# A third place for the value rows, writes ahead of reads, a later gelu table, and unused products on TensorE

## The chip, the cores and the metric

The kernel runs on one core of a Trainium2 chip. The metric is the device time of one execution in microseconds (us); a version is judged by the median of its runs.

## What is computed

Four sequences of 512 tokens, width 128, go through a cross attention, a quantised feed-forward net, a second cross attention, and six layers of windowed attention, each with a feed-forward net of its own. Cut to what matters here:

```
# x (4,512,128), ctx (4,77,128), mask all true
x = x + softmax(LN(x) Wq . (ctx Wk) / 8) (ctx Wv) Wo + bo        # 16 heads of 64
x = x + bitlinear(gelu(bitlinear(LN(x), W1, b1)), W2, b2)         # ternary weights, 8-bit rows
x = x + softmax(LN(x) . ctx / sqrt(128)) ctx                      # no weights
for l in range(6):                                                # windows of 32 tokens
    x = x' + local_attention(rotate(l2norm(q)), rotate(l2norm(k)), v) Wo[l]
    x = x + (a * gelu(gate)) W2[l] + b2[l]
```

## The kernel before, in words

The program has two blocks with a barrier between them. `first_layers` does the first three layers, `local_layers` the six windowed ones; the rows of the activations stay in SBUF throughout.

**The first block.** The 2048 rows are 8 units of two tiles of 128 rows. It is a software pipeline written out by hand: each engine has a list `work(run)`, and `all_units` (line 264) goes through 16 steps; `run(behind, job)` does `job` for unit `step - behind`, if there is such a unit. So in step s the first attention works on the units s to s-3, the quantised net on s-4 to s-6, the second attention on s-7, s-8. Steps 0 to 3 fill the pipeline, from step 8 on no new unit comes in, and in the last steps only the back part of the list is left. Each engine does its list in order, and every job waits on semaphores of the engines that feed it.

Before any unit passes, the heads' weights are folded. The attention's values are multiplied with `Wo` head by head: for each of the four sequences b, TensorE (PE) makes four banks of products (`values_through_wo`, line 802; it sits after the scores of tile 1 in PE's list), ScalarE (ACT) takes each bank out into `vw_rows` (`take_out`, line 619), and SyncE (SP) writes the 77 x 16 x 128 rows to DRAM (`vw_flat`, line 289) and reads them back in another layout (`vw`, lines 291 and 292). `vw_rows` has two places. ACT waits with sequence 2 until the write of sequence 0 has landed, and with sequence 3 until that of sequence 1 has. SP waits for the landing of each write, then issues its two reads, and only then goes on to the next sequence's write. After the value products PE transposes the ternary weights `w1q`, `w2q` (line 809) into two banks that the last value products held, and then goes on with the scores (`c_score`, lines 830 and 831) and, in `c_output` (line 857), multiplies the probabilities with `vw`.

ScalarE has one table of functions loaded at a time. `use_gelu` asks for the one with gelu, `use_exp` for the one with exp and ln; where a function is not in the table that is loaded, a load (`ACT_TABLE_LOAD`) stands ahead of it. The list has `run(5, use_exp)` at its head and `run(1, use_gelu)` ahead of `run(4, t_gelus, 0)`. `root` (lines 658 to 662) gives ln and exp for the inverse deviations; VectorE (DVE) needs them in `refine` (line 491).

**The local block.** 48 halves (6 layers x 4 sequences x 2 halves of 256 rows) go through a pipeline 5 deep in the same style. PE's `project` (line 1638) makes eight banks of q and k (j = 0 to 3 for two tiles) and four of v; ACT squares and copies them, DVE sums and scales, GpSimd (POOL) rotates them (lines 1220 to 1228, six operations for each tile), PE turns them (`turn_qk`, line 1655), and scores, softmax, weighing and the feed-forward net follow. `open_scores` (line 1645) makes two products, once, ahead of the first `turn_qk`, so that the score banks can be accumulated into.

Of the kernel before, what the change touches and what calls it, by code (L numbers as in the profile page):

```python
# [14 lines left out]
B, S, D = 4, 512, 128  # L15
# [68 lines left out]
def first_layers(nc, x_sb, ident, w, a):  # L84
# [18 lines left out]
    with ExitStack() as ctx:  # L103
# [24 lines left out]
        amat = sb("amat", [P, B, HEADS, M])  # L128
        vw_rows = sb("vw_rows", [M, 2, HEADS, D])
        vw = sb("vw", [P, B, CHUNKS, D])  # L130
# [53 lines left out]
        rows_set, made, act_out, dve_out = sem("rows_set"), sem("made"), sem("act_out"), sem("dve_out")  # L184
        vw_flat_out = sem("vw_flat_out")
        vw_moved = [sem("vw_moved_%d" % b) for b in range(B)]
# [77 lines left out]
        def all_units(work):  # L264

            for step in range(UNITS + DEEP - 1):
                def run(behind, job, *args):
                    if 0 <= step - behind < UNITS:
                        job(step - behind, *args)
                work(run)  # L270

# [3 lines left out]
        def _(sp):  # L275
# [10 lines left out]
            for b in range(B):  # L286
                for e in range(E_VW + NQ * b, E_VW + NQ * (b + 1)):
                    product_out(sp, e)
                sp.dma_start(vw_flat[b].rearrange("(h m) d -> m h d", m=M), vw_rows[:, b % 2, :, :]).then_inc(vw_flat_out, 16)
                sp.wait_ge(vw_flat_out, 16 * b + 16)  # L290
                sp.dma_start(vw[:, b, 0:CHUNKS - 1, :], vw_flat[b, 0:HM - LAST, :].rearrange("(c p) d -> p c d", p=P)).then_inc(vw_moved[b], 16)
                sp.dma_start(vw[0:LAST, b, CHUNKS - 1, :], vw_flat[b, HM - LAST:HM, :]).then_inc(vw_moved[b], 16)
# [297 lines left out]
        def _(act):  # L590
# [3 lines left out]
            def take_out(e):  # L594
# [11 lines left out]
                elif e < E_WS:  # L606
                    dst, src = amat[:, :, e - E_A, :], bank[:, 0:B * M].rearrange("p (b m) -> p b m", b=B)
                elif e < E_VW:
                    dst, src = vT[:, e - E_V, :], bank[:, 0:B * M]
                elif e >= E_W:  # L610
                    dst = w1T[:, :] if e == E_W else w2T[:, :, :].rearrange("p c d -> p (c d)")
                    src = bank.bitcast(BF16)[:, 0:H]
                else:
                    b, g = divmod(e - E_VW, NQ)
                    h0 = 8 * (g // 2) + g % 2
                    if b >= 2:
                        act.wait_ge(vw_flat_out, 16 * (b - 1))
                    dst, src = vw_rows[:, b % 2, h0:h0 + 7:2, :], bank[0:M, :].rearrange("p (h n) -> p h n", h=4)
                act.activation(dst, src, ACT.Copy, scale=s).then_inc(act_out, 1)
# [88 lines left out]
            def work(run):  # L708
# [15 lines left out]
                run(7, root, "l")  # L724
                run(1, use_gelu)
                run(4, t_gelus, 0)
# [11 lines left out]
        def _(pe):  # L738
# [206 lines left out]

            all_units(work)


def local_layers(nc, x_sb, ident, shared, a, out):
# [7 lines left out]
    with ExitStack() as ctx:  # L957
# [668 lines left out]
        @block.tensor  # L1626
        def _(pe):
            def project(l, b, u, t, j):

                h = half(l, b, u)  # L1630
                if j in (0, 4):
# [7 lines left out]
                          start=True, stop=True).then_inc(proj_made if j < 4 else values_projected[t], 1)  # L1639

            def open_scores():

                pe.wait_ge(set_done, SET)
                for par in range(2):
                    last = pe.matmul(ps[:, PB_S + par, :], ident_bf[:, :], wmask[:, 0, :, :].rearrange("p w j -> p (w j)"), start=True, stop=True)
                last.then_inc(scores_open, 1)

            def turn_qk(l, b, u, t, g):
                T = 2 * half(l, b, u) + t
                if T == 0 and g == 0:  # L1650
                    open_scores()
                pe.wait_ge(rotated, T + 1)
# [263 lines left out]
```

## Time and profile before

| what | value |
|---|---|
| runs | 1923.43, 1926.45, 1927.55 us (median 1926.45) |
| profiled execution | 1921.45 us, span of its instructions 1919.6 us |
| mean granted clock of TensorE | 0.968 of full |
| busy | PE 94%, ACT 80%, POOL 80%, DVE 73% |
| first block | 0 to 260.3 us of the span |
| local block | 260.3 to 1919.6 us |

The 1.85 us between the profiled execution's time and its span lie around the first and the last instruction. The granted clock is a share of 2.4 GHz; 0.50 is the lower of its two levels, 1.2 GHz. A busy PE says that a product is under way, not that it runs at full clock.

### The profile page before, as it was taken

The page shows a single profiled execution, that of the slowest core. Times are in us where ns is not written, and L with a number is a line of the kernel's source. Part 1 is how long each engine was busy: PE and PEld are TensorE (multiplying, and loading weights), DVE is VectorE, ACT ScalarE, POOL GpSimd, SP SyncE. Part 2 cuts the span into 40 slices and gives each one's busy share as a digit, 9 for nine tenths or more (in the row PEclk, how much of TensorE's full clock was granted, in tenths as well). Part 3 has the DMA queues.
Part 4 walks back from the last instruction along what each step waited for, and adds up shares of the span by engine and source line. Part 5 has one row for each costly group of instructions (what it writes and reads, how often), then busy time and mean ns, then how long its engine had stood idle before and what let it go on. Part 6 is the DMA issues. An engine that isn't in the chain of part 4 may idle for free. (4 is left out here: it accounts for less than half of the span.)

```text
span 1919.6 us, 78096 instructions
## 1 busy us (share of the span) xinstructions
PE 1804.1 (94%) x31832; PEld 1271.3 (66%) x31832; DVE 1403.3 (73%) x3018; ACT 1542.2 (80%) x3093; POOL 1526.5 (80%) x795
## 2 busy tenths in 40 slices
PE   7899657999999999999999999999999999999996
PEld 5566423667677766677676767677776777666765
DVE  3579545777777777777777777777777777777764
ACT  5567646888888888888888888888888888888873
POOL 2379859988888887988888888889887888878840
PEclk8889768999999999999999999999999999999998
DMA  3600000010103010012101031110121010210101
GB/s 98 183 1 1 1 23 21 25 45 22 45 25 97 24 45 25 22 44 80 45 22 44 25 89 32 38 32 22 44 80 45 22 45 25 55 34 25 44 25 44
DMA packets 50212, 79.90 MB, mean 42 GB/s; under 512 B 13212, under 2 KB 35534, under 8 KB 49102
## 3 DMA queue, kind: packets, MB, share of 16 engines
q1 hardware_dynamic: 49181, 73.95, 13.9%
q8 instruction: 257, 4.21, 0.9%
q10 hardware_dynamic: 528, 1.05, 0.2%
q14 instruction: 86, 0.70, 0.1%
q0 software_dynamic: 160, 0.00, 0.0%
HBM read 23.48 MB, written 3.57 MB: 14 GB/s over the span
## 5 line engine op out<-in xcount | busy, mean ns | idle before, releaser
L1220 POOL TENSOR_TENSOR rot<-raw,tab 128x1024 f32<-128x1024 f32 x192 | 453.2, 2360 | 190.3 <-DVE raw L1301 135.6
L1638 PE MATMUL ps_l<-wqkv,xT 128*128 128x512 f32 x1152 | 580.4, 607 | 8.9 <-ACT raw L1473 4.6
L1222 POOL TENSOR_TENSOR raw<-raw,tab 128x1024 f32<-128x1024 f32 x192 | 453.8, 2363 | 15.1
L1272 DVE TENSOR_REDUCE ps_l<-sq 128x8 f32<-128x512 f32 x384 | 263.2, 691 | 112.0 <-ACT sq L1467 111.5
L1467 ACT ACTIVATE sq<-ps_l 128x512 f32<-128x512 f32 x384 | 230.6, 601 | 51.7 <-PE ps_l L1638 47.9
L1638 PEld LDWEIGHTS ps_l<-wqkv,xT 128*128 128x128 f32 x1152 | 192.2, 193 | 100.3 <-issue 48.5
L1655 PE MATMUL ps_l<-ident,rot 128*128 128x128 f32 x1536 | 240.3, 280 | 17.7 <-POOL rot L1228 13.6
L1655 PEld LDWEIGHTS ps_l<-ident,rot 128*128 128x128 f32 x1536 | 178.2, 142 | 93.5 <-issue 59.6
L1473 ACT ACTIVATE raw<-ps_l 128x512 f32<-128x512 f32 x384 | 225.6, 601 | 12.4 <-POOL rot L1228 12.4
L1301 DVE TENSOR_TENSOR raw<-raw,ps_l 128x1024 f32<-128x1024 f32 x192 | 229.6, 1217 | 5.4
L1227 POOL TENSOR_TENSOR rot<-rot,raw 128x1024 f32<-128x1024 f32 x96 | 226.6, 2361 | 7.5
L1228 POOL TENSOR_TENSOR rot<-rot,raw 128x1024 f32<-128x1024 f32 x96 | 227.3, 2368 | 0.0
L1675 PEld LDWEIGHTS ps_l<-kT_l,qT 64*32 64x32 f32 x12288 | 135.5, 105 | 80.5 <-issue 80.5
L1675 PE MATMUL ps_l<-kT_l,qT 64*32 64x64 f32 x12288 | 170.4, 224 | 14.9 <-issue 14.5
L1535 ACT ACTIVATE oT<-ps_l 128x512 f32<-128x512 f32 x192 | 115.2, 600 | 79.5 <-PE ps_l L1727 76.9
L1736 PE MATMUL ps_l<-oT,lwo 128*128 128x256 f32 x768 | 173.9, 379 | 1.5 <-ACT qT L1509 0.8
L1736 PEld LDWEIGHTS ps_l<-oT,lwo 128*128 128x128 f32 x768 | 145.7, 190 | 40.9 <-issue 22.6
L1711 PE MATMUL ps_l<-v_l,prT_l 64*32 64x65 f32 x6144 | 165.7, 224 | 0.0
L1711 PE MATMUL ps_l<-vs,prT_l 64*32 64x65 f32 x6144 | 161.2, 225 | 0.4 <-issue 0.4
L1711 PEld LDWEIGHTS ps_l<-v_l,prT_l 64*32 64x32 f32 x6144 | 134.1, 105 | 32.4 <-issue 32.4
L1778 PE MATMUL ps_l<-xc,lw 128*128 128x256 f32 (+1 forms) x576 | 150.1, 385 | 0.9 <-ACT xc L1552 0.9
L1318 DVE TENSOR_REDUCE mx_l<-ps_l 128x8 f32<-128x512 f32 x192 | 131.4, 684 | 23.5 <-PE ps_l L1675 23.5
(222 smaller groups left out, 3473.2 us busy)
## 6 DMA issues: line engine op xcount, KB each, us to landing
vs<-v_l SPq DMA_DIRECT2D x48, 390.0 KB, 4.0
vs<-v_l SPq DMA_DIRECT2D x120, 130.0 KB, 3.3
vs<-v_l SPq DMA_DIRECT2D x48, 260.0 KB, 4.1
wqkv<-in_wqkv SPq DMA_DIRECT2D x6, 1536.0 KB, 7.6
lwo<-in_lwo SPq DMA_DIRECT2D x48, 64.0 KB
vw_flat<-vw_rows SPq DMA_DIRECT2D x4, 616.0 KB
vw<-vw_flat SPq DMA_DIRECT2D x4, 576.0 KB, 4.2
lw<-in_w SPq DMA_DIRECT2D x6, 341.0 KB
```

The source lines that it names most:

```text
L1220: pool.tensor_tensor(w, r, tab[:, u, 2 * k, t:t + 1, :].broadcast_to([P, HEADS, DH]), ALU.mult).then_inc(rot_step, 1)
L1222: pool.tensor_tensor(r, r, tab[:, u, 2 * k + 1, t:t + 1, :].broadcast_to([P, HEADS, DH]), ALU.mult).then_inc(rot_step, 1)
L1227: pool.tensor_tensor(w[:, :, 0, :], w[:, :, 0, :], r[:, :, 1, :], ALU.add)
L1228: pool.tensor_tensor(w[:, :, 1, :], w[:, :, 1, :], r[:, :, 0, :], ALU.add).then_inc(rotated, 1)
L1272: dve.tensor_reduce(n2[:, t, 8 * j:8 * j + 8], sq[:, i % NSQ, :].rearrange("p (h d) -> p h d", d=DH), X_AXIS, ALU.add).then_inc(n2_done, 1)
L1301: dve.tensor_tensor(r, r, inverse, ALU.mult).then_inc(scaled, 1)
L1467: act.activation(sq[:, i % NSQ, :], ring("project", t, j), ACT.Square).then_inc(sq_ready, 1)
L1638: pe.matmul(ring("project", t, j), xT[:, b, c0:c0 + P], w, start=True, stop=True).then_inc(proj_made if j < 4 else values_projected[t], 1)
L1655: last = pe.transpose(ring("qk", t, g)[:, c * P:(c + 1) * P], rot[:, t, (4 * g + c) * P:(4 * g + c + 1) * P], ident[:, :])
L1675: last = pe.matmul(ps[WIN * g:WIN * g + WIN, PB_S + par, c:c + 64], qT[rows, u, 4 * g2 + j, WIN * w:WIN * w + WIN], kT[rows, u, 4 * g2 + j ...
L1711: last = pe.matmul(ps[WIN * g:WIN * g + WIN, PB_O + xy, j * DV:(j + 1) * DV], prT[rows, s % 2, j, WIN * g:WIN * g + WIN], places[xy][g][ro ...
L1736: last = pe.matmul(ring("project_out")[:, 0:HALF], wo[:, c, :], oT[:, c, :], start=(c == 0), stop=(c == PAIRS - 1))
```

## The change

Four edits, three of them in the first block.

1. `vw_rows` has three places, and only sequence 3 waits, for the write of sequence 0. SP issues all four writes as their rows come, then waits for each in turn and issues the reads. Each write has a semaphore of its own.
2. `use_gelu` stands at the same place of ACT's list, but for the unit 4 behind, not 1: it runs in steps 4 to 11 in place of 1 to 8.
3. From step 10 on, PE makes two unused products of 128x128 by 128x512 in bf16, into a bank that nobody reads, after each of its jobs.
4. In the local block `open_scores` moves ahead to behind the fourth projection, and an unused product follows each q and k projection of the first two halves but for the first tile's (12 products in all).

```diff
-        vw_rows = sb("vw_rows", [M, 2, HEADS, D])
+        vw_rows = sb("vw_rows", [M, 3, HEADS, D])
...
-                sp.dma_start(vw_flat[b].rearrange("(h m) d -> m h d", m=M), vw_rows[:, b % 2, :, :]).then_inc(vw_flat_out, 16)
-                sp.wait_ge(vw_flat_out, 16 * b + 16)
+                sp.dma_start(vw_flat[b].rearrange("(h m) d -> m h d", m=M), vw_rows[:, b % 3, :, :]).then_inc(vw_flat_out[b], 16)
+            for b in range(B):
+                sp.wait_ge(vw_flat_out[b], 16)
                 sp.dma_start(vw[:, b, 0:CHUNKS - 1, :], vw_flat[b, 0:HM - LAST, :].rearrange("(c p) d -> p c d", p=P)).then_inc(vw_moved[b], 16)
...
-                    if b >= 2:
-                        act.wait_ge(vw_flat_out, 16 * (b - 1))
+                    if b == 3:
+                        act.wait_ge(vw_flat_out[0], 16)
...
-                run(1, use_gelu)
+                run(4, use_gelu)
                 run(4, t_gelus, 0)
...
+            def keep_busy(units):
+
+                pe.wait_ge(c_shifted, 2 * TILES)
+                for _ in range(2):
+                    pe.matmul(ps[:, 0, :], ident_bf[:, :], w1T[:, :], start=True, stop=True)
+
+            def work_and_fill(run):
+                def run_and_fill(behind, job, *args):
+                    unit = run(behind, job, *args)
+                    if unit is not None and unit + behind > UNITS + 1:
+                        keep_busy(unit)
+                work(run_and_fill)
+
+            all_units(work_and_fill)
...
+                if h == 0 and t == 0 and j == 3:
+                    open_scores()
+                if h < 2 and j < 4 and h + t > 0:
+                    pe.matmul(ps[:, PB_O, :], ident_bf[:, :], wmask[:, 0, :, :].rearrange("p w j -> p (w j)"), start=True, stop=True)
```

**SP's queue, the value rows.** Before, and behind it the changed kernel:

```order
L289 DMA vw_flat<-vw_rows 77x16x128
L291 DMA vw<-vw_flat 128x9x128
L292 DMA vw<-vw_flat 80x128
L289 DMA vw_flat<-vw_rows 77x16x128
L291 DMA vw<-vw_flat 128x9x128
L292 DMA vw<-vw_flat 80x128
```

```order
L290 DMA vw_flat<-vw_rows 77x16x128 x4
L293 DMA vw<-vw_flat 128x9x128
L294 DMA vw<-vw_flat 80x128
L293 DMA vw<-vw_flat 128x9x128
L294 DMA vw<-vw_flat 80x128
```

All four writes now stand ahead of the first read; the constants for the local block stay behind the last read.

**ScalarE, step 4 of the first block** (xqT is the quantised net's input, ln_y and ln_h are the roots, hid_f the hidden rows). Before, and behind it the changed kernel:

```order
L667 ACTIVATE xqT<-ps_f 128x256
L658 ACT_TABLE_LOAD
L658 ACTIVATE ln_y_t<-ln_mv_t,eps 128x2
L660 ACT_TABLE_LOAD
L660 ACTIVATE ln_y_t<-ln_y_t 128x2
L662 ACTIVATE ln_h_t<-ln_y_t 128x2
L641 ACTIVATE pr_c<-pr_c 128x1232
L670 ACT_TABLE_LOAD
```

```order
L669 ACTIVATE xqT<-ps_f 128x256
L660 ACTIVATE ln_y_t<-ln_mv_t,eps 128x2
L662 ACTIVATE ln_y_t<-ln_y_t 128x2
L664 ACTIVATE ln_h_t<-ln_y_t 128x2
L643 ACTIVATE pr_c<-pr_c 128x1232
L672 ACT_TABLE_LOAD
```

Two loads ahead of the roots are gone; in steps 1 to 4 there are ten fewer in all, and none is added later.

**TensorE, from step 10 of the first block** (w2T with hqT is the second layer, xnT_x the second attention's scores, vw the first attention's output). Before, and behind it the changed kernel:

```order
L882 MATMUL ps_f<-w2T,hqT 128x128 x4
L895 MATMUL ps_f<-ctxT_scaled,xnT_x 128x77 x2
L857 MATMUL ps_f<-vw,early 128x128 x10
L903 MATMUL ps_f<-ident,pr_x 77x128 x2
L875 MATMUL ps_f<-ident,hid_f 128x128 x4
```

```order
L884 MATMUL ps_f<-w2T,hqT 128x128 x4
L952 MATMUL ps_f<-w1T,ident_bf 128x512 x2
L897 MATMUL ps_f<-ctxT_scaled,xnT_x 128x77 x2
L952 MATMUL ps_f<-w1T,ident_bf 128x512 x2
L859 MATMUL ps_f<-vw,early 128x128 x10
L952 MATMUL ps_f<-w1T,ident_bf 128x512 x2
L905 MATMUL ps_f<-ident,pr_x 77x128 x2
L952 MATMUL ps_f<-w1T,ident_bf 128x512 x2
```

A pair stands behind each job, 45 pairs to the end of the block; the jobs' own order is as it was.

## Rows read from the trace of the kernel before

**Rows 1.** The page's first part: busy time and share of the span.

```profile
PE 1804.1 (94%) x31832; PEld 1271.3 (66%) x31832; DVE 1403.3 (73%) x3018; ACT 1542.2 (80%) x3093; POOL 1526.5 (80%) x795
```

**Rows 2.** Stretches: bounds, length, busy us of each engine, PE's clock, DMA share, GB/s.

```profile
57.90:65.50 7.60, 7.54 (x20) 3.33 (x21) 1.60 (x2) 2.34 (x5) 0.00 (x0) 0.50 0.59 175
107.30:117.60 10.30, 10.30 (x33) 6.75 (x33) 6.96 (x19) 3.63 (x5) 8.45 (x10) 0.51 0.00 0
129.00:203.90 74.90, 66.17 (x442) 49.27 (x441) 65.83 (x205) 52.91 (x118) 68.60 (x72) 1.00 0.00 1
203.90:240.00 36.10, 21.57 (x112) 16.62 (x111) 22.16 (x98) 22.14 (x58) 31.03 (x37) 0.63 0.00 1
240.00:260.00 20.00, 10.18 (x42) 7.30 (x40) 6.81 (x34) 8.62 (x33) 7.08 (x10) 0.50 0.00 1
285.00:318.00 33.00, 22.95 (x184) 11.87 (x184) 10.76 (x18) 16.40 (x34) 32.45 (x15) 0.69 0.00 0
```

**Rows 3.** Timeline of ScalarE: start, us, instruction, idle before it and releaser.

```profile
40.51 1.28 ACT L641 ACT_TABLE_LOAD   x1
41.81 1.23 ACT L641 ACTIVATE pr_c<-pr_c 128x1232 f32<-128x1232 f32 x1
42.94 3.96 ACT L619 ACTIVATE vw_rows<-ps_f 77x512 f32<-77x512 f32 x8
49.61 2.05 ACT L619 ACTIVATE vw_rows<-ps_f 77x512 f32<-77x512 f32 x4 [2.70 <-DMA vw_flat<-vw_rows]
57.22 2.05 ACT L619 ACTIVATE vw_rows<-ps_f 77x512 f32<-77x512 f32 x4 [5.57 <-DMA vw_flat<-vw_rows]
```

**Rows 4.** Timeline of VectorE: the shift of tile 1's scores, ahead of its exponentials.

```profile
40.43 0.80 DVE L452 TENSOR_TENSOR pr_c<-ps_f,mx_c 128x616 f32<-128x616 f32 x1
```

**Rows 5.** Timeline of SP's queue: the issues of the value rows.

```profile
45.06 0.31 SPq L289 DMA_DIRECT2D vw_flat<-vw_rows  x1
49.54 0.38 SPq L291 DMA_DIRECT2D vw<-vw_flat  x1
...
50.74 0.31 SPq L289 DMA_DIRECT2D vw_flat<-vw_rows  x1
```

**Rows 6.** Timeline of TensorE from the weights' transposes to the first output.

```profile
43.57 4.62 PE L802 MATMUL ps_f<-wo,vT 64*77 64x128 f32 x64 [1.47 <-ACT vw_rows L619]
...
57.96 0.58 PE L809 MATMUL ps_f<-ident_bf,w1q 128*128 128x128 bf16 x4 [5.10 <-ACT vw_rows L619]
...
58.96 0.43 PE L830 MATMUL ps_f<-mask_row,ones_bf 1*128 1x308 bf16 x1
...
60.65 0.43 PE L830 MATMUL ps_f<-mask_row,ones_bf 1*128 1x308 bf16 x1
...
66.43 0.30 PE L830 MATMUL ps_f<-mask_row,ones_bf 1*128 1x308 bf16 x1
...
67.38 0.30 PE L830 MATMUL ps_f<-mask_row,ones_bf 1*128 1x308 bf16 x1
...
71.00 2.39 PE L857 MATMUL ps_f<-vw,early 128*128 128x128 f32 x20
```

**Rows 7.** Timeline of ScalarE in step 4: the two loads ahead of the roots.

```profile
99.93 1.28 ACT L658 ACT_TABLE_LOAD   x1
...
101.54 1.28 ACT L660 ACT_TABLE_LOAD   x1
```

**Rows 8.** Timeline of VectorE in step 4: its wait for the roots.

```profile
103.31 0.17 DVE L491 SCALAR_TENSOR_TENSOR ps_f<-ps_f,ln_h_t 128x2 f32<-128x2 f32 x1 [3.46 <-ACT ln_h_t L662]
```

**Rows 9.** Timeline of TensorE in step 4: its wait for VectorE.

```profile
106.02 0.63 PE L846 MATMUL ps_f<-ident,pr_c 128*128 128x128 f32 x4 [1.74 <-DVE hid_f L515]
```

**Rows 10.** Timeline of TensorE: pairs of bf16 products of 128x512 at either clock.

```profile
214.06 1.06 PE L869 MATMUL ps_f<-w1T,xqT 128*128 128x512 bf16 x2
...
277.27 0.59 PE L1645 MATMUL ps_l<-wmask,ident_bf_l 128*128 128x512 bf16 x2
```

**Rows 11.** Timeline of GpSimd in the tail of the first block.

```profile
231.52 0.80 POOL L341 TENSOR_SCALAR ln_x_l<-x_sb,ln_mv_l,ln_r_l 128x128 f32<-128x128 f32 x1 [2.36 <-PE ps_f L815]
```

More of the change, by code:

```diff
@@ L184, in first_layers @@
         rows_set, made, act_out, dve_out = sem("rows_set"), sem("made"), sem("act_out"), sem("dve_out")
-        vw_flat_out = sem("vw_flat_out")
+        vw_flat_out = [sem("vw_flat_out_%d" % b) for b in range(B)]
         vw_moved = [sem("vw_moved_%d" % b) for b in range(B)]
@@ L269, in run @@
                         job(step - behind, *args)
+                        return step - behind
                 work(run)
@@ L615, in take_out @@
                     h0 = 8 * (g // 2) + g % 2
-                    if b >= 2:
-                        act.wait_ge(vw_flat_out, 16 * (b - 1))
-                    dst, src = vw_rows[:, b % 2, h0:h0 + 7:2, :], bank[0:M, :].rearrange("p (h n) -> p h n", h=4)
+                    if b == 3:
+                        act.wait_ge(vw_flat_out[0], 16)
+                    dst, src = vw_rows[:, b % 3, h0:h0 + 7:2, :], bank[0:M, :].rearrange("p (h n) -> p h n", h=4)
                 act.activation(dst, src, ACT.Copy, scale=s).then_inc(act_out, 1)
@@ L944, in work @@
                 run(8, l_turn)
-            all_units(work)
+            def keep_busy(units):
[9 more added lines that the diff above has]
+            all_units(work_and_fill)
 def local_layers(nc, x_sb, ident, shared, a, out):
@@ L1627, in _, with open_scores @@
         def _(pe):
+            def open_scores():
+                pe.wait_ge(set_done, SET)
+                for par in range(2):
+                    last = pe.matmul(ps[:, PB_S + par, :], ident_bf[:, :], wmask[:, 0, :, :].rearrange("p w j -> p (w j)"), start=True, stop=True)
+                last.then_inc(scores_open, 1)
             def project(l, b, u, t, j):
@@ L1639, in project @@
                           start=True, stop=True).then_inc(proj_made if j < 4 else values_projected[t], 1)
[L1641 to L1646, printed above, removed]
+                if h == 0 and t == 0 and j == 3:
+                    open_scores()
+                if h < 2 and j < 4 and h + t > 0:
+                    pe.matmul(ps[:, PB_O, :], ident_bf[:, :], wmask[:, 0, :, :].rearrange("p w j -> p (w j)"), start=True, stop=True)
             def turn_qk(l, b, u, t, g):
                 T = 2 * half(l, b, u) + t
-                if T == 0 and g == 0:
-                    open_scores()
                 pe.wait_ge(rotated, T + 1)
```

## The prediction
> **What bounds the kernel now.** The page first: PE is busy for 94% of the span and the others for 80% or less [rows 1]. That average is made by the local block, 1660 us of 1920, of which the change touches the first two halves only; its steady part keeps its time. So everything is decided in the first 345 us, and I read those by stretches and then by timelines [rows 2]. There are four regimes.
>
> - *The filling of the first block, up to about 129 us.* PE sets the pace: its list runs without a gap between 66 and 90 us, and GpSimd and VectorE wait for it. Two things break it. The value rows keep PE idle for 5.10 us ahead of the weights' transposes [rows 6], because ACT waits for landings, 2.70 and 5.57 us [rows 3]. And in step 4 ACT loads two tables ahead of the roots [rows 7], VectorE waits 3.46 us [rows 8], PE then 1.74 us [rows 9]. Behind each of these the granted clock is 0.50 for 7.6 us and 0.51 for 10.3 us, and PE is busy through both [rows 2]: there the low clock is paid in full.
> - *129 to 204 us.* The clock is 1.00, GpSimd busy for 68.6 of 74.9 us [rows 2]. It sets the pace; this stretch moves as a whole.
> - *The tail, 204 to 260 us.* Clock 0.63, then 0.50. GpSimd is busy for 31.0 of the first 36.1 us, PE for 21.6 [rows 2]; behind 240 us nobody is busy for long, and jobs follow one another from engine to engine.
> - *The filling of the local block.* From 285 to 318 us GpSimd is busy for 32.45 of 33 us while PE runs at 0.69 clock [rows 2]: the rotation sets the pace, not PE.
>
> **The change part by part.** The reference is the profiled execution's own 1921.45 us; the median of the runs is 5.0 us above it, and I carry that difference over.
>
> *Three places and writes ahead (edit 1).* ACT begins with the value rows at 42.94. The table load ahead goes, but the exponentials then wait for VectorE's shift, done at 40.43 + 0.80 = 41.23, against their start at 41.81 [rows 3, 4]: 0.5 us gained, not 2.6. So the rows of sequence 0 are out, and its write issued, at about 44.5 instead of 45.06, and it lands, after the 4.5 us that it took before (45.06 to 49.54) [rows 5], at 49.0. Sequences 1 and 2 need no wait. PE makes eight banks in 4.62 us, 0.58 each [rows 6]; twelve more from 43.1 end at 50.0, so ACT has taken sequence 2 out by 48.5 and starts with sequence 3 at 49.0, where it started at 57.22 [rows 3]. The weights' transposes started 0.74 us after that (57.96) [rows 3, 6], now at about 50.0 because PE is just done with the last bank. **Gain 8.0 us** at this point. Bounds: 8.2 if the landing alone decides, 6.3 if the write of sequence 0 takes the 6.5 us (50.74 to 57.22) that the one of sequence 1 took with reads beside it [rows 3, 5].
>
> PE's wait of 5.10 us shrinks to under 1 us, so what went before the low clock is gone. The four pairs of scores that follow took 1.69 us each (58.96 to 60.65) at the low clock and take 0.95 (66.43 to 67.38) at full [rows 6]: 4 x 0.74 = **3.0 us**. Lower bound 0, if the clock falls all the same.
>
> The reads come later than before in the queue, and PE needs `vw` of sequence 0 at 71.00 - 11.0 = 60.0. The last write is issued at 49.0 + 2.05 + 0.2 = 51.3, the first read at 51.7. With the 4.5 us that a landing took alone [rows 5], it is there at 56 to 57: 3 us to spare, at no cost. That cover is thin (rival A).
>
> *Later gelu table (edit 2).* Ten loads of 1.28 us go, 12.8 us of ACT. Most lie beside PE's work. The two in step 4 don't: without them the roots are ready 2.6 us sooner, VectorE starts at 100.8, and the bank that PE waits for at 104.3 is free at 103.7. PE's 1.74 us go [rows 9], and with them the low clock behind: 10.3 us of PE's work at 0.51 are 5.2 us at full clock, so 5.1 us are saved [rows 2]. **Together 6.8 us.** Bounds: 1.7 without the clock, 7.5 with two PE waits of 0.3 and 0.4 us on ACT. Next in line in this step is VectorE, and PE itself. The Trainium skill (ScalarE: Activation LUTs, What ACT_TABLE_LOAD costs) puts a switch at about 2.66 us, since a drain of 1.38 us comes on top of the load. Here the exponentials start at 41.81, right at the end of the load that started at 40.51 [rows 3]: no drain shows. By the page ACT would gain 26.6 us, not 12.8, and the sum would be the same, since either is more than the 1.74 us that PE waits.
>
> *Unused products in the tail (edit 3).* 45 pairs. At full clock a pair takes 0.59 us to its end, at the low one 1.06 [rows 10], and holds PE for some 0.43 or 0.85. PE's list is in order, so a job that is ready while a pair runs waits for it. Take the stretch behind which GpSimd waits 2.36 us for PE at 231.52 [rows 11]: six jobs lie between. At full clock the pairs add about as much there as the jobs lose, so up to 240 us I take 0, with GpSimd as cover; if the clock stays low the cover is gone (rival C). From 240 on, half of the 10.18 us of PE work at 0.50 is 5.1 us [rows 2], the most that can be won; about half of it lies in waits' shadow, and pairs take back some: **1.0 us** gained. From below: 4 us lost, if each of some five jobs in line waits 0.85 us.
>
> *Unused products and `open_scores` in the local block (edit 4).* Twelve products, 0.21 or 0.43 us each, 2.6 to 5.1 us of PE, beside a GpSimd that is busy for 32.45 of 33 us [rows 2]: 0. Bounds: 2 us won if PE's clock is higher when PE takes over from GpSimd after 318 us, 3 us lost if the last seven, at 0.43, all delay it.
>
> Sum: 8.0 + 3.0 + 6.8 + 1.0 = 18.8 us. 1921.45 - 18.8 = 1902.7 for a profiled execution, 1926.45 - 18.8 = **1907.6** for the median.
>
> **The rivals.**
>
> *A. The values come late.* The reads stand behind four writes. If the last write takes 6.5 us as above and the read 4.5 more [rows 3, 5], `vw` is there at 62.3 and PE waits 2.3 us; with a clock that falls behind it, as it did behind 1.74 us [rows 2, 9], 5 us more. Total 1914.9. Against it: the read that shared the engines before was itself the competitor, and now the first three writes are over by then. The Trainium skill (DMA: Bandwidth & Descriptors, Queues, rings and completion order) says that each DMA engine takes a queue's descriptors in ring order, so a read can't pass the writes ahead of it. [...]
>
> *B. Step 4 keeps its stall.* VectorE or the bank order takes the place of the tables, or another wait of some 2 us lets the clock fall. The 6.8 us stay: 1914.4. For it: VectorE is busy for 65.8 of 74.9 us soon after [rows 2].
>
> *C. Slower: the pairs run at the low clock.* Then 45 x 0.85 = 38.3 us of them stand in PE's list from 204 to 260 us. With the jobs, 21.6 + 10.2 us of which some 5 ran at full clock before [rows 2] and take 5 us more, that is 75 us where there were 56, and the last jobs' waits on other engines, some 5 us, still come on top: 24 us lost, and 3 in the local block. 1907.6 + 1.0 + 27 = 1935. It decides where the pairs at the low clock don't bring it up. Against it: in both low stretches in which PE was busy throughout the clock rose again within 10.3 us [rows 2].
>
> *D. The change doesn't do what it says.* The clock falls in the tail in spite of the pairs, but comes back at times: 3 us lost there rather than 1 won, 1911.6.
>
> **How the numbers follow.** Forecast 0.60, A 0.12, B 0.12, C 0.06, D 0.10. The range reaches down to 1900, where the tail gives most of its 5.1 us and the waits of 0.7 us go too, and with A, B and D up to 1917; C and both of A and B together stay outside. About 0.2% (3.9 us) is what a measurement of this kernel can tell from no change. The forecast, A, B and D all lie 9 us or more below 1926.45: 0.94, of which I leave 0.01 for their worst sums. Faster 0.93; of C 0.04 are slower, and 0.03 within.
>
> **What would show it.** In the changed profile: ACT takes out sequence 3 from about 49 us with at most one wait; the first product with `vw` stands at 60, 11 us sooner, with no wait on a DMA (A if there is one); the clock is 1.00 from 50 to 115 us; the roots of step 4 follow without a load, and the first product of the next step stands 18 us sooner (B if 11). The clock between 204 and 250 us is near 1.00 (D if about 0.7, C if 0.5 with PE busy throughout), the barrier comes at 260.3 - 18.8 = 241.5 us, and the rotation starts 11 us behind it. If the barrier comes 18 us or more sooner and the end doesn't, the local estimate was wrong; if PE's list moves up by less than 7 us at the weights' transposes, the landing of the first write was.

## The result and the profile after

The changed kernel takes 1909.1 us (median of six runs, 1903.25 to 1916.02), against 1925.8 us for the kernel before in the same session: 0.9914 of it, 95% interval 0.9893 to 0.9934, and 16.7 us less by the medians. It was measured twice more: 1905.3 us, ratio 0.9894 [0.9876, 0.9912], and 1911.3 us, ratio 0.9917 [0.9897, 0.9936]. The median of its 18 runs is 1907.4 us. The profiled execution took 1910.22 us with a span of 1908.4.

**One correction for phase first.** In the set-up, before anything that the change touches, TensorE's granted clock is low for a while, a mean of 0.69 from 22 to 38 us before and of 0.68 after, but where in this stretch it is low differs between executions. So tile 1's first score product, which stands ahead of the value rows, starts at 35.48 us before and at 37.35 after, 1.9 us that the change has nothing to do with. I call that start **s**, and read marks as "s + so much". Before:

```profile
35.48 0.30 PE L830 MATMUL ps_f<-mask_row,ones_bf 1*128 1x308 bf16 x1
```

ScalarE's timeline after answers to [rows 3]:

```profile
43.13 1.23 ACT L643 ACTIVATE pr_c<-pr_c 128x1232 f32<-128x1232 f32 x1 [2.06 <-DVE pr_c L454]
44.27 5.90 ACT L621 ACTIVATE vw_rows<-ps_f 77x512 f32<-77x512 f32 x12
50.93 2.05 ACT L621 ACTIVATE vw_rows<-ps_f 77x512 f32<-77x512 f32 x4 [0.76 <-DMA vw_flat<-vw_rows]
```

Three sequences go out without a wait, and the fourth waits 0.76 us for the landing of the first write, where there were 2.70 and 5.57 us. Less s, it starts at 13.6; the prediction's 49.0 was 13.5.

SP's queue answers to [rows 5]. A row "x4" groups four issues and runs from the first one's start to the last one's end.

```profile
46.39 7.39 SPq L290 DMA_DIRECT2D vw_flat<-vw_rows  x4
53.82 3.11 SPq L293 DMA_DIRECT2D vw<-vw_flat  x1
```

The first read is issued 7.4 us behind the first write, and the issue itself takes 3.11 us where it took 0.38.

TensorE's timeline answers to [rows 6]:

```profile
37.35 0.30 PE L832 MATMUL ps_f<-mask_row,ones_bf 1*128 1x308 bf16 x1
...
44.90 6.64 PE L804 MATMUL ps_f<-wo,vT 64*77 64x128 f32 x96 [0.93 <-ACT vw_rows L621]
51.67 0.38 PE L811 MATMUL ps_f<-ident_bf,w1q 128*128 128x128 bf16 x4
...
52.47 0.30 PE L832 MATMUL ps_f<-mask_row,ones_bf 1*128 1x308 bf16 x1
...
53.42 0.30 PE L832 MATMUL ps_f<-mask_row,ones_bf 1*128 1x308 bf16 x1
...
62.21 2.47 PE L859 MATMUL ps_f<-vw,early 128*128 128x128 f32 x20 [0.78 <-issue]
```

The 5.10 us of idle time ahead of the weights' transposes are gone; they start at s + 14.3 where it was s + 22.5. Scores follow at a pitch of 0.95 us where it was 1.69. The first product with `vw` starts at s + 24.9 where it was s + 35.5. Ahead of it PE is idle for 0.78 us, for which the timeline names no releaser. The landings do: the second of the two reads of sequence 0 is issued at 56.97 us and lands 5.15 us later, at 62.12, and the product starts at 62.21. In all nine profiles with three places and the writes ahead of the reads the product starts 0.09 us behind that landing. So this is the wait on a DMA that the prediction named as the sign of its rival A, at 0.78 us.

Step 4, ScalarE and then TensorE, answers to [rows 7] and [rows 9]:

```profile
90.52 0.29 ACT L660 ACTIVATE ln_y_t<-ln_mv_t,eps 128x2 f32<-128x2 f32 x1
...
91.07 0.20 ACT L664 ACTIVATE ln_h_t<-ln_y_t 128x2 f32<-128x2 f32 x1
```

```profile
92.15 2.39 PE L859 MATMUL ps_f<-vw,early 128*128 128x128 f32 x20
94.38 1.04 PE L848 MATMUL ps_f<-ident,pr_c 128*128 128x128 f32 x8
```

The roots follow one another without a load, and the eight transposes of probabilities go through in one piece where PE had stopped for 1.74 us among them.

The stretches, to be held against [rows 2] (bounds, length, busy us of each engine, PE's clock, DMA share, GB/s):

```profile
50.00:58.00 8.00, 7.77 (x51) 4.44 (x49) 3.20 (x5) 3.78 (x8) 0.00 (x0) 1.00 0.80 233
88.00:98.00 10.00, 9.66 (x58) 6.63 (x57) 8.36 (x22) 6.39 (x13) 6.91 (x7) 1.00 0.01 2
98.00:110.00 12.00, 11.26 (x65) 7.71 (x66) 10.38 (x26) 6.96 (x15) 11.29 (x12) 1.00 0.01 1
110.00:185.00 75.00, 68.52 (x449) 51.37 (x448) 66.75 (x201) 53.48 (x117) 68.33 (x72) 0.98 0.00 1
185.00:220.00 35.00, 27.34 (x174) 17.76 (x173) 22.38 (x95) 24.33 (x60) 29.77 (x37) 0.95 0.01 2
220.00:243.00 23.00, 15.27 (x90) 8.86 (x90) 8.94 (x46) 10.10 (x37) 11.64 (x14) 1.00 0.00 0
267.00:300.00 33.00, 23.40 (x186) 12.22 (x187) 9.92 (x17) 16.21 (x33) 32.45 (x15) 0.69 0.00 0
```

Both low stretches of the filling are gone, the middle is as long as it was and as full of GpSimd, and the tail runs at 0.95 to 1.00 where it ran at 0.63 and 0.50. The pairs are seen in it, ahead of one of PE's own jobs here:

```profile
212.91 0.59 PE L952 MATMUL ps_f<-w1T,ident_bf 128*128 128x512 bf16 x2
213.35 0.38 PE L871 MATMUL ps_f<-w1T,xqT 128*128 128x512 bf16 x1
```

The end of it, from GpSimd's timeline (the row with `tab` is its first work behind the barrier, the one with `rot` the first rotation). Before, and behind it after:

```profile
260.60 3.37 POOL L1208 TENSOR_TENSOR tab<-tabs,gains 128x128 f32<-128x128 f32 x8 [1.87 <-POOLq L103]
271.45 2.35 POOL L1220 TENSOR_TENSOR rot<-raw,tab 128x1024 f32<-128x1024 f32 x1 [7.48 <-DVE raw L1301]
```

```profile
243.35 3.37 POOL L1223 TENSOR_TENSOR tab<-tabs,gains 128x128 f32<-128x128 f32 x8 [1.62 <-POOLq L103]
254.20 2.35 POOL L1235 TENSOR_TENSOR rot<-raw,tab 128x1024 f32<-128x1024 f32 x1 [7.48 <-DVE raw L1316]
```

Both are 17.25 us sooner, or 19.1 when s is taken off. The rotation starts 10.85 us behind the tables in both kernels. At the 189th of the 192 groups of rotations the lead is still 16.8 us (1817.75 to 1800.94), but at the end of the span it is 11.2 (1919.6 to 1908.4). The last 50 us lost 5.6 of it, and the windows say where. Before, and behind it after:

```profile
1870.00:1900.00 30.00, 23.59 (x544) 18.89 (x544) 13.90 (x35) 13.30 (x24) 0.00 (x0) 1.00 0.14 38
```

```profile
1870.00:1890.00 20.00, 15.61 (x176) 12.15 (x176) 5.11 (x13) 7.13 (x12) 0.00 (x0) 0.74 0.00 1
1890.00:1908.00 18.00, 9.64 (x56) 6.24 (x54) 7.55 (x19) 5.20 (x9) 0.00 (x0) 0.74 0.21 60
```

PE's longer idle times in the last 50 us are nearly the same (2.16, 1.62 and 2.04 us among them in both); the clock differs. The changed kernel in its second profile, whole_again, kept 1.00 in that place:

```profile
1867.00:1885.00 18.00, 12.66 (x184) 9.76 (x184) 6.31 (x19) 7.91 (x14) 0.00 (x0) 1.00 0.00 1
```

That execution took 1905.09 us, 5.1 less than the first profile, of which 1.8 were there at the barrier already. So a part of the spread between executions of one kernel, 1902.95 to 1916.02 over the 18, comes from where the clock falls at the end, and no single profile can price an edit of 3 us by its span. The marks of the first block serve better, once s is taken off: in the six profiles that have edits 1 and 2 and the 45 pairs as they are, the barrier stands between s + 205.6 and s + 206.7. But the kernel before has one profile, and fill_only, which is the same program up to step 10, shows that its marks move: the first product with `vw` stands at s + 37.6 there and at s + 35.5 in the kernel before. What is measured against that one profile is uncertain by some 2 us.

### The profile page after: what moved, and what is told of

It is laid out like the page before. It is cut to its first block and busy times, and to the rows that moved or that the text cites. A ratio compares the mean times of both kernels' runs of the same rounds, so it can differ in the third digit from the quotient of the medians.

```text
span 1908.4 us, 78286 instructions
## 1 busy us (share of the span) xinstructions
PE 1812.9 (95%) x31934; PEld 1274.1 (67%) x31934; DVE 1404.0 (74%) x3018; ACT 1529.4 (80%) x3083; POOL 1526.5 (80%) x795
```

## The experiments

Twelve runs in three sessions, each beside the kernel before on the same chip; two of them are the changed kernel again. The table has, for the profiled execution of each, s and three marks less s: the start of the weights' transposes, the first product with `vw`, and the barrier (the first `tab` row of GpSimd). Behind them stand the median of all runs and its ratio to the kernel before with its interval.

| kernel | s | transposes | first vw | barrier | median us | ratio |
|---|---|---|---|---|---|---|
| before | 35.48 | 22.5 | 35.5 | 225.1 | | |
| changed | 37.35 | 14.3 | 24.9 | 206.0 | 1909.1 | 0.9914 [0.9893, 0.9934] |
| rows_only | 37.35 | 15.2 | 25.3 | 212.1 | 1914.4 | 0.9949 [0.9930, 0.9969] |
| gelu_only | 35.73 | 21.8 | 36.8 | 218.8 | 1924.3 | 0.9994 [0.9979, 1.001] |
| rows_gelu | 35.98 | 14.3 | 24.8 | 208.0 | 1907.4 | 0.9916 [0.9898, 0.9935] |
| no_local | 35.39 | 14.3 | 24.6 | 205.7 | 1911.6 | 0.9932 [0.9909, 0.9955] |
| whole_again | 35.99 | 14.3 | 24.5 | 205.6 | 1905.3 | 0.9894 [0.9876, 0.9912] |
| end_fill | 36.62 | 14.3 | 24.9 | 206.7 | 1911.7 | 0.9912 [0.9892, 0.9931] |
| double_fill | 36.40 | 14.3 | 24.6 | 211.5 | 1918.5 | 0.9952 [0.9936, 0.9968] |
| fill_only | 37.35 | 22.5 | 37.6 | 222.7 | 1927.1 | 1.0005 [0.9991, 1.002] |
| whole_third | 36.83 | 14.3 | 24.8 | 206.7 | 1911.3 | 0.9917 [0.9897, 0.9936] |
| no_local_again | 37.15 | 14.3 | 24.9 | 206.1 | 1914.8 | 0.9930 [0.9912, 0.9949] |
| three_inorder | 36.13 | 14.3 | 23.9 | 206.3 | 1909.9 | 0.9914 [0.9899, 0.9929] |
| two_ahead | 36.75 | 18.4 | 27.7 | 209.9 | 1911.4 | 0.9927 [0.9907, 0.9947] |

### rows_only: edit 1 alone

The kernel before with three places and the writes ahead of the reads:

```diff
-        vw_rows = sb("vw_rows", [M, 2, HEADS, D])
+        vw_rows = sb("vw_rows", [M, 3, HEADS, D])
...
-                    if b >= 2:
-                        act.wait_ge(vw_flat_out, 16 * (b - 1))
+                    if b == 3:
+                        act.wait_ge(vw_flat_out[0], 16)
```

Expected: 

> Edit 1 alone (three places, four writes ahead of the reads). My theory: PE comes to the weights' transposes 8 us sooner and runs the four score pairs behind them at full clock, 11 us in all; the stall of step 4 and its low clock stay, so 1926 - 11 = 1915 (ratio 0.994). Rival (reads late behind four writes): PE waits for the values at the first output, 1918 or more. Rival (the first block is held by GpSimd anyway): under 5 us.

Measured: 1914.4 us, as expected. The barrier comes 13.0 us sooner than in the profile before, not 11.0. The surprise is step 4, which still has its loads (the second starts at 93.24) and its stall (ScalarE, then TensorE):

```profile
91.64 1.28 ACT L659 ACT_TABLE_LOAD   x1
92.93 0.30 ACT L659 ACTIVATE ln_y_t<-ln_mv_t,eps 128x2 f32<-128x2 f32 x1
```

```profile
97.71 0.63 PE L847 MATMUL ps_f<-ident,pr_c 128*128 128x128 f32 x4 [1.74 <-DVE hid_f L516]
```

```profile
97.00:103.00 6.00, 5.29 (x25) 3.11 (x26) 5.79 (x15) 4.26 (x8) 3.92 (x5) 1.00 0.00 0
```

The wait is the same 1.74 us to a hundredth, and behind it the clock is 1.00 where it was 0.51 [rows 2, 9]. So the stall alone doesn't bring the low clock. It would be easy to credit edit 1, as the first stall and the low clock behind it are gone. fill_only rules that out. Up to step 10 it is the kernel before, it has the first stall and the low clock behind it, it has the second stall of 1.74 us, and behind that one its clock is 1.00 all the same:

```profile
59.89 0.58 PE L810 MATMUL ps_f<-ident_bf,w1q 128*128 128x128 bf16 x4 [3.58 <-ACT vw_rows L620]
...
109.98 0.63 PE L847 MATMUL ps_f<-ident,pr_c 128*128 128x128 f32 x4 [1.74 <-DVE hid_f L516]
```

```profile
60.00:73.00 13.00, 13.00 (x38) 6.50 (x36) 5.59 (x7) 2.94 (x7) 1.89 (x1) 0.51 0.67 195
107.00:120.00 13.00, 10.77 (x62) 7.00 (x61) 12.32 (x28) 8.23 (x12) 9.74 (x12) 1.00 0.00 0
```

So whether the clock falls behind this stall differs between executions of the same instructions; what decides it stays open. The start of `c_output`, less s, shows what that does to the marks. The 5th tile's stands right ahead of the stall of step 4, the 14th tile's ahead of the tail:

| kernel | 1st tile | 5th tile | 7th tile | from 5th to 7th | 14th tile |
|---|---|---|---|---|---|
| before | 35.52 | 65.96 | 89.17 | 23.21 | 152.54 |
| fill_only | 37.60 | 68.05 | 87.25 | 19.20 | 150.62 |
| gelu_only | 36.84 | 66.70 | 84.02 | 17.32 | 147.39 |
| rows_only | 25.27 | 55.79 | 74.99 | 19.20 | 138.36 |
| rows_gelu | 24.78 | 54.72 | 72.03 | 17.31 | 135.41 |
| changed | 24.86 | 54.80 | 72.11 | 17.31 | 135.49 |

The stall costs 1.9 us (19.2 against 17.3), with edit 1 and without it, and the low clock behind it another 4.0 (23.2 against 19.2) where it comes. Ahead of the tail edit 1 is worth 14.2 us against the profile before and 12.3 against that of fill_only.

### gelu_only: edit 2 alone

```diff
-                run(1, use_gelu)
+                run(4, use_gelu)
```

Expected: 

> Edit 2 alone (ten table loads fewer). My theory: PE's wait in step 4 and the low clock behind it go, 6.8 us: 1919 (0.9965). Rival (the low clock has another cause, or the loads were hidden): 1.7 us or less, 1924 to 1926.

Measured: 1924.3 us, not told apart from the kernel before; the expected 1919 was missed. The barrier does come 6.3 us sooner than in the profile before. PE's wait in step 4 is gone, and the clock is 1.00 (100 to 112 us). But the low stretch behind the value rows is longer, 0.55 and 0.50 from 49 to 70 us where it had been 57.9 to 65.5:

```profile
49.00:57.00 8.00, 4.80 (x32) 4.42 (x32) 0.00 (x0) 2.27 (x5) 0.00 (x0) 0.55 0.55 161
57.00:70.00 13.00, 12.48 (x33) 6.03 (x34) 5.16 (x7) 3.39 (x7) 1.25 (x1) 0.50 0.65 191
```

The first product with `vw` comes 1.3 us later (s + 36.8 against s + 35.5). That is no price of edit 2, as fill_only has it at s + 37.6 without that edit. Ahead of the tail edit 2 is worth 5.2 us against the profile before and 3.2 against that of fill_only. Behind the barrier the profiled execution loses 3.2 us between the first rotation and the end of the span (1651.4 us against 1648.2).

### rows_gelu: edits 1 and 2

```diff
+        vw_rows = sb("vw_rows", [M, 3, HEADS, D])
...
+                run(4, use_gelu)
```

Expected: 

> Edits 1 and 2, no unused products at all. My theory: 11.0 + 6.8 = 17.8 us, 1908 (0.9908), within 2 us of the whole change (1909.1). Rival (the unused products carry a part): 1912 or more. Rival (they cost more than they give): 1906 or less.

Measured: 1907.4 us, as expected. The barrier comes 17.1 us sooner than in the profile before, less than 13.0 + 6.3 = 19.3. That isn't shown to be the edits' doing: ahead of the tail the two are worth 17.1 us together and 14.2 + 5.2 apart when the profile before is the measure, but 15.2 together and 12.3 + 3.2 apart when fill_only's is. The low clock of step 4, which was in the profile before and not in fill_only's, is in both the 13.0 and the 6.3. On top of edit 1 the later table is worth 3.0 us ahead of the tail (0.5 at the first product with `vw`, 0.6 up to the 5th tile, 1.9 for the stall) and 4.1 us at the barrier, where rows_only also had a low clock from 182 to 189 us. In the timed runs on one chip it is 7.0 us (1914.4 against 1907.4), with intervals that just overlap. The tail of the first block is at half clock:

```profile
204.00:244.00 40.00, 21.70 (x88) 16.04 (x88) 17.39 (x82) 19.61 (x64) 22.80 (x26) 0.50 0.00 1
```

### no_local and no_local_again: edits 1, 2 and 3

The changed kernel without what edit 4 adds; `open_scores` is back ahead of the first `turn_qk`.

```diff
-                if h == 0 and t == 0 and j == 3:
-                    open_scores()
-                if h < 2 and j < 4 and h + t > 0:
-                    pe.matmul(ps[:, PB_O, :], ident_bf[:, :], wmask[:, 0, :, :].rearrange("p w j -> p (w j)"), start=True, stop=True)
```

Expected of the first: 

> The whole change without the twelve products in the local block, open_scores back at its old place. My theory: the rotation on GpSimd sets the pace there, so it makes no difference, 1909 (0.9914). Rival (the products delay PE where it takes over): 3 us less, 1906. Rival (they hold the clock up): 2 us more, 1911.

Expected of the second: 

> Edits 1, 2 and the products of the first block's tail, without the twelve products and the early opening where the local block fills, once more beside the changed kernel on one chip. Theory (those are worth nothing, and the 1911.6 of the first time came from where the steady part happened to lose 5 us): within 2 us of the changed kernel. Rival (they keep the later halves from a slower course: in the three profiles without them that also have the tail's products the sixteenth rotation comes 2 us later against the first one): 4 to 6 us above the changed kernel, 1911 to 1913.

Measured: 1911.6 and 1914.8 us. The tail's products bring the barrier 2 us forward (208.0 to 205.7 and 206.1), but not the end. Against the changed kernel the second is 3.5 us slower on the same chip; the intervals overlap. Over all runs, each divided by the mean of the kernel before in its session, the mean is 0.9931 for these 12 and 0.9907 for the changed kernel's 18, a difference of 0.24% with 0.15% to either side (twice the standard error), some 4.6 us. That is the rival of that expectation, but the profiles don't show it as cleanly. The stretches from 28 us behind the first rotation on, of whole_third and then of no_local_again:

```profile
282.40:296.40 14.00, 10.40 (x155) 5.42 (x157) 3.90 (x7) 9.22 (x19) 13.76 (x7) 0.85 0.00 1
296.40:313.40 17.00, 13.02 (x198) 7.32 (x180) 12.70 (x19) 11.82 (x26) 16.77 (x8) 1.00 0.21 56
```

```profile
282.00:296.00 14.00, 10.02 (x32) 4.50 (x38) 3.90 (x7) 8.21 (x17) 13.76 (x7) 0.62 0.00 0
296.00:313.00 17.00, 14.26 (x297) 8.68 (x297) 9.93 (x16) 12.03 (x25) 14.80 (x8) 0.96 0.21 57
```

This is where the pace passes from GpSimd to PE. With the clock at 0.85 and 1.00 GpSimd is busy for 30.5 of 31 us; with 0.62 and 0.96, for 28.6. In this pair that is 4.4 us by the 17th rotation (118.8 against 123.2 us behind the first), and 7.0 by the 192nd. But whole_again, with the same twelve products, had 0.62 and 0.96 there too and reached the 17th at 121.7. And rows_gelu, with none, had 0.66 and 1.00 and reached it at 120.7. So that the twelve products act through the clock of this stretch isn't shown. That they matter shows in the whole block: from the first to the 192nd rotation it takes 1570.7 to 1572.5 us in the four profiles that have pairs in the tail but not the twelve products (no_local, no_local_again, end_fill, fill_only), and 1563.6 to 1569.9 us in the other ten, with both or with neither. So in these profiles what the pairs bring at the barrier is lost behind it where the twelve are missing, in a way that stays open.

### double_fill: four products instead of two behind each late job

```diff
-                for _ in range(2):
+                for _ in range(4):
```

Expected: 

> The changed kernel with four unused products behind each late job of the first block instead of two, 90 more in all. Theory (a pair costs PE some 0.43 us at full clock, 19 us in all, and is free while GpSimd sets the pace up to 240 us): doubling takes away what is left of PE's slack, so the barrier comes 1 to 6 us later against the fifth score product than in the changed kernel, the clock stays at 1.00 to the barrier, and the time is 1912. Rival (all of it lies in PE's waits): barrier and time unchanged, 1908. Rival C of the prediction in a weaker form (PE is the bound there already): 19 us later, 1927.

Measured: 1918.5 us, ratio 0.9952 against 0.9894 for the changed kernel on the same chip: 11 us slower (0.58% of 1927). The barrier is 5.9 us later than in whole_again (s + 211.5 against 205.6), at the upper end of what was expected, and the end loses another 5; the expected 1912 us was too low. The clock is not the cause; it is 1.00 from 181 us to the barrier. The tail in double_fill, and behind it in whole_again:

```profile
190.00:220.00 30.00, 29.43 (x178) 17.92 (x180) 16.23 (x69) 17.26 (x45) 22.60 (x27) 1.00 0.00 1
```

```profile
190.00:220.00 30.00, 22.98 (x137) 14.40 (x138) 17.79 (x79) 19.14 (x50) 25.45 (x29) 0.94 0.01 1
```

PE is busy for 29.4 of 30 us and has become the bound ahead of 220 us; with pairs it was busy for 23.0 and GpSimd for 25.5. GpSimd's longest wait for PE there is 4.31 us where it was 2.57. So the 45 pairs sit within PE's slack, and there is room for little more.

### fill_only: edit 3 alone

The kernel before, with `keep_busy` behind each late job as in the diff of the change.

```diff
+            all_units(work_and_fill)
```

Expected: 

> The kernel before with nothing but the unused products in the tail of its first block. Theory (they bring the clock back to 1.00 from 204 us on and win what the jobs behind 240 us lose at half clock, the 2 us by which the barrier moved when they were added to the other two edits): barrier 2 us sooner against the fifth score product, 1924. Rival (they matter only where PE is close to being the bound, so nothing here): barrier within 0.5 us, 1924 to 1926. Rival (the pairs delay jobs): 1927 or more.

Measured: 1927.1 us, ratio 1.0005; the expected 1924 was missed. The barrier comes 2.5 us sooner, of which 1.9 were there at the last scaling of probabilities (s + 159.6 against 161.5), ahead of the tail, so at most the small rest is the products'. At the end nothing is left. The run is worth more as something else: up to step 10 it is a second profile of the kernel before, and rows_only was read against it above.

### end_fill: unused products in front of PE's waits at the end

The kernel of no_local with unused bf16 products in the last two halves, for instance ahead of `turn_xn`:

```diff
+            def fill(h, place, n):
+                if h >= HALVES - 2:
+                    for _ in range(n):
+                        pe.matmul(place, ident_bf[:, :], wmask[:, 0, :, :].rearrange("p w j -> p (w j)"), start=True, stop=True)
...
+                fill(h, ring("xn"), 6)
```

Expected: 

> Edits 1, 2 and the products of the first block's tail, none where the local block fills, and in the last two halves of the local block unused bf16 products in front of PE's waits, each into the bank that the waiting job writes next. Theory (the end of the program loses 5 us where the clock falls there, and PE is idle in those waits anyway): the granted clock stays at 1.00 up to the last 20 us, the gain at the end is that of the barrier, 17 us, and the median is 1904, with runs that lie closer together than those of the change. Rival 1 (the products delay the jobs behind them): 1912 or more with the clock at 1.00. Rival 2 (the clock of the end doesn't depend on them): the same as the change, 1908.

Measured: 1911.7 us, ratio 0.9912; its runs spread from 1903.9 to 1916.9 as before. The profiled execution needs 88.4 us from the last group of rotations to the end, against 85.7 and 87.3 in no_local and no_local_again, from which it differs by these products and by the waits moved ahead of them, and 84.2 in whole_again. So the profile shows nothing won there, though the clock is high for longer:

```profile
1860.00:1880.00 20.00, 16.73 (x353) 12.18 (x356) 9.05 (x23) 7.19 (x14) 0.00 (x0) 0.93 0.19 51
1880.00:1895.00 15.00, 12.65 (x172) 9.21 (x152) 4.83 (x11) 4.73 (x8) 0.00 (x0) 0.98 0.01 1
```

The expected 1904 was wrong. The products raise the clock in that stretch; that they hold up the jobs behind them by as much is argued, and no run splits the two. The timed runs leave a small gain open: 0.9912 against 0.9932 and 0.9930, measured on other chips, with intervals that overlap.

### whole_again and whole_third: the changed kernel again

Expected of the first: 

> The changed kernel once more, on the chip and beside the runs of the three kernels that follow. Theory (the parts are worth 13 us for the value rows, 4 for the later table, 2 for the products in the tail of the first block, and 2 to 6 of them are lost at random where the clock falls in the last 55 us of the program): 1908, between 1904 and 1914, and in the profile the barrier 17 us or more ahead of the kernel before. Rival (the products in the local block cost some 3 us, since the local block of the first profile of the change was 6 us longer than before): 1911 or more, and the first rotation more than 10.9 us behind the first table product of GpSimd.

Expected of the second: 

> The changed kernel, for comparison with the next kernel on one chip. From the two measurements so far, 1909.1 and 1905.3: 1907, between 1904 and 1912.

Measured: 1905.3 and 1911.3 us, both as expected; the barrier stands at s + 205.6 and s + 206.7, and the rotation 10.8 us behind it.

### three_inorder and two_ahead: which half of edit 1 carries it

In three_inorder the reads stand behind each write's landing, ahead of the next write, as before the change:

```diff
-            for b in range(B):
                 sp.wait_ge(vw_flat_out[b], 16)
```

In two_ahead the four writes stand ahead of the reads, but there are two places:

```diff
-                    if b == 3:
-                        act.wait_ge(vw_flat_out[0], 16)
+                    if b >= 2:
+                        act.wait_ge(vw_flat_out[b - 2], 16)
```

Expected of three_inorder: 

> The changed kernel with its three places, but each sequence's reads issued right behind the landing of its write and ahead of the next write, as before the change. Theory (ScalarE waits for the landing of the first write only, so the order of the rest can't hold it, and the values of sequences 1 to 3 are needed late): the weights' transposes 14.3 us behind the fifth score product and the first product with the value rows 24.9 us behind it, as in the changed kernel, time 1907. Rival (the writes ahead of the reads carry a part of the 8 us): the weights' transposes 2 us or more later.

Expected of two_ahead: 

> The changed kernel with its writes ahead of its reads, but two places for the value rows instead of three: sequence 2 waits for the landing of write 0, sequence 3 for that of write 1. Theory (ScalarE then waits for two landings, the second issued some 2 us behind the first): sequence 3 starts 2 to 3 us later than with three places, the weights' transposes 16.5 us behind the fifth score product instead of 14.3, PE idle for 2 us ahead of them, and the clock behind decides what comes on top: 1910 if it stays, 1914 if it falls. Rival (the third place carries all of the gain): the weights' transposes 20 us or more behind it.

Measured: three_inorder reaches the weights' transposes at s + 14.3 like the changed kernel, and takes 1909.9 us. Its order of issues has the first read out before the second write, and PE has no wait ahead of `vw`:

```profile
45.17 0.31 SPq L290 DMA_DIRECT2D vw_flat<-vw_rows  x1
49.64 0.38 SPq L292 DMA_DIRECT2D vw<-vw_flat  x1
...
51.19 0.31 SPq L290 DMA_DIRECT2D vw_flat<-vw_rows  x1
```

```profile
60.04 2.39 PE L858 MATMUL ps_f<-vw,early 128*128 128x128 f32 x20
```

So the third place alone carries the gain, and writes ahead of reads give nothing on top; they even cost 0.5 to 1.0 us at the first product with `vw` (s + 23.9 against s + 24.5 to 24.9), which is not left at the barrier. The rows of sequence 0 have landed at s + 18.4 in three_inorder and at s + 24.8 in the changed kernel, where the product has to wait for them. The Trainium skill (DMA: Bandwidth & Descriptors, Queues, rings and completion order) has each DMA engine take a queue's descriptors in ring order, though a later one may finish its write before an earlier one. The traces are in line with that and don't prove it: the first read landed 6.87 us after the start of its issue behind four writes and 4.08 behind one, and nearly all of the difference is the issue itself, 3.11 against 0.38 us.

two_ahead lies between: transposes at s + 18.4, not 16.5 as expected, so with two places the order of the queue alone takes 4.1 of the 8.2 us. ScalarE waits only 0.59 us for the second landing. But PE, idle for 2.06 us, then needs 4.20 us for its last 32 value products. In the kernel before the same 32 took 2.61 us behind the same wait:

```profile
52.97 1.25 ACT L621 ACTIVATE vw_rows<-ps_f 77x512 f32<-77x512 f32 x2 [0.59 <-DMA vw_flat<-vw_rows]
```

```profile
50.25 2.61 PE L802 MATMUL ps_f<-wo,vT 64*77 64x128 f32 x32 [2.06 <-ACT vw_rows L619]
```

```profile
50.98 4.20 PE L804 MATMUL ps_f<-wo,vT 64*77 64x128 f32 x32 [2.06 <-ACT vw_rows L621]
```

```profile
50.98:55.18 4.20, 4.20 (x34) 4.04 (x35) 0.00 (x0) 3.17 (x6) 0.00 (x0) 0.59 0.59 172
```

The clock fell in the midst of them, to a mean of 0.59, where it was 1.00 before; that is 1.6 of the 1.9 us that were not expected. Behind them it is 1.00 again. It takes 1911.4 us, and its barrier is 3.6 us behind that of three_inorder.

## Why the prediction was right, and where it was not

- *The time*: 1907.6 us forecast, 1909.1, 1905.3 and 1911.3 measured, all inside the range.
- *Three places, 8.0 us*: 8.2 at the weights' transposes, against the profile before as against fill_only's. The mechanism held: one landing wait of 0.76 us is left. In rows_only, which keeps the table load ahead of the value rows, the gain is 7.3 us; the prediction had put 0.5 us on that load. Of its two halves only the third place was needed; the prediction had not separated them.
- *Scores at full clock, 3.0 us*: with the 8.2 the first product with `vw` is 10.6 us sooner, 11.0 expected. At the last scores ahead of it the gain was 11.6 us; 0.9 of that goes in PE's wait of 0.78 us for the landing. The prediction had 3 us to spare there. It had the rows landed at 56 to 57 us, which is s + 20.5 to 21.5; they had landed at s + 24.8. The first read's issue took 3.11 us, so it landed 6.87 us behind the issue's start, not 4.5, and the second read 1.43 us after it. So rival A came in part, at 0.78 us of its 2.3 and without a fall of the clock.
- *The later table, 6.8 us*: the step that failed is "PE's 1.74 us go, and with them the low clock behind". The wait is worth what was said, 1.9 us, and two small waits ahead of it, which stood in the upper bound, another 0.6. The low clock isn't the wait's: fill_only and rows_only have the same wait and 1.00 behind it. Where it came, it cost 4.0 us, not 5.1. The 5.1 us were read off one profile, and the barrier came out near the forecast because the comparison was with that same profile. On top of edit 1, edit 2 is worth 4.1 us at the barrier.
- *The sum of edits 1 and 2, 17.8 us*: 17.1 at the barrier against the profile before; ahead of the tail also 17.1, but 15.2 against fill_only's. That it came so near is in part luck.
- *Pairs in the tail, 1.0 us*: 1.3 to 2.4 us at the barrier on top of the other two edits. Up to 240 us GpSimd was the cover as said, and double_fill shows it used up with twice as many. Rival C is out: the pairs did bring the clock back. Rival D too: the clock fell briefly (0.95 from 185 to 220 us) and was 1.00 from 220 to 243. What the prediction missed is that these us don't reach the end by themselves: rows_gelu without the pairs measured 0.9916, no_local with them 0.9932 and 0.9930.
- *Local block, 0*: the rotation is 10.85 us behind the barrier as said, and the cover, GpSimd busy for 32.45 of 33 us, is the same row. The term was likely mis-sized in what comes behind the cover: with the pairs there, the twelve products seem to be worth 4.6 us, with 2.9 to either side, where the bound was 2. Whether edits 3 and 4 together are worth anything stays open: 0.9916 [0.9898, 0.9935] without, 0.9914, 0.9894 and 0.9917 with.
- *From barrier to end*: the prediction carried 18.8 us through to the end. The profile of the change lost 5.6 of them in the last 50 us, where the clock fell. Over many runs the loss is smaller (the mean ratio of 0.9907 is 18 us), as the kernel before will pay it at times too. That is argued: its one profile, at 1921.45 us, is one that didn't.

## What to carry to other kernels

When a producer waits for a buffer's way out, count which landing it needs with one more place: here the third place turned 8.3 us of waits into 0.76, in either order of the queue. Don't book a low clock behind a short stall as that stall's price from one profile. Look first whether a second profile of the same instructions has it too: here one had it and one had not, a difference of 4 us, as large as the edit. And price small edits at a mark near them that repeats (here the barrier less a mark ahead of the change), with more than one profile of the kernel before, then ask with enough timed runs whether the end sees it: 6.3 us at the barrier were worth 0.06% in gelu_only.

## What was not expected of the hardware

- One and the same stall, 1.74 us on the same operation with the same releaser, was followed by a granted clock of 0.51 for 10.3 us in the kernel before and by 1.00 in rows_only and in fill_only, which runs the same instructions as the kernel before up to there. And 2.06 us of idle time ahead of the same 32 products was followed by 1.00 in the kernel before and by 0.59 in two_ahead.
- In the last 50 us, the kernel before and the changed one run the same jobs with nearly the same longer idle times on PE, and the granted clock was 1.00 up to 1900 us in the one's profile and 0.74 for 20 us in the other's; 5.6 us went in those 50. The changed kernel's second profile had 1.00 again.
- The issue of a read behind four writes held SP for 3.11 us, where it took 0.38 behind one.
- A table load and its user stand back to back: in rows_only the load at 91.64 takes 1.28 us and the root starts at 92.93. The Trainium skill (ScalarE: Activation LUTs, What ACT_TABLE_LOAD costs) adds a drain of 1.38 us; none shows here.
